# ScalarE's order within a pair, and the order of the start: transposed rows ahead of the second graph's edges, conv taps ahead of the other weights

## The edit

In each step ScalarE makes the edges of graph 0, then hT of pair i+1, then the edges of graph 1, then the adjacency copies of pair i+2. In the start stage the taps are loaded ahead of the other layer 1 weights, the small vectors are loaded from ScalarE's queue, VectorE makes both tap differences before the residual of pair 0 and norms pair 1 after it, and GpSimd makes the batch-norm and gate vectors before any root. VectorE's splits of the weights in step 0 are regrouped: `split_own` comes after `msg_b`, `split_shared` between `norm_x1` and the second mask.

```diff
--- before.py
+++ after.py
@@ -265,13 +265,11 @@
             sp.dma_start(rows[:], rows_in.unsqueeze(0).broadcast_to([P, 2, P])).then_inc(weights_in[0], 16)
             sp.dma_start(w0[:], w0_in).then_inc(weights_in[0], 16)
             load(1, 1)
-            sp.dma_start(cols[:], cols_in).then_inc(weights_in[3], 16)
-            sp.dma_start(bse[:], bse_in.unsqueeze(0).broadcast_to([P, FEATS])).then_inc(weights_in[3], 16)
+            sp.dma_start(taps[:, 1:TAPS + 1, :].rearrange("p k o -> p (k o)"), w2_in).then_inc(weights_in[2], 16)
             sp.dma_start(w_f[:, W1:W1 + P], w1_in).then_inc(weights_in[1], 16)
             sp.dma_start(w_f[:, WHH:WIH], whh_in).then_inc(weights_in[1], 16)
             sp.dma_start(w_f[:, WIH:W2].rearrange("p (c g) -> p c g", c=2), wih_in).then_inc(weights_in[1], 16)
             sp.dma_start(wms[:], wms_in).then_inc(weights_in[1], 16)
-            sp.dma_start(taps[:, 1:TAPS + 1, :].rearrange("p k o -> p (k o)"), w2_in).then_inc(weights_in[2], 16)
 
             def step(i, q):
                 if exists(i + 2):
@@ -378,7 +376,7 @@
                         if exists(n - 1):
                             pe.wait_ge(n_in_ready, n)
                         if isinstance(n, int) and n == 0:
-                            pe.wait_ge(weights_hi, 4)
+                            pe.wait_ge(weights_hi, 2)
                     if k == HALF:
                         pe.wait_ge(c1_hi_ready, 2 * n + 2)
                         if isinstance(n, int) and n == 0:
@@ -391,7 +389,7 @@
                         pe.wait_ge(cs_hi_ready, n + 1)
                         pe.wait_ge(cs_lo_ready, n + 1)
                     if k == 6 * HALF + 2 * SHARED and isinstance(n, int) and n == 0:
-                        pe.wait_ge(weights_lo, 4)
+                        pe.wait_ge(weights_lo, 5)
                     if own:
                         part, odd = run // 2, 1 - run % 2
                         at = DIFFS + ((1 - odd) * HALF + tap) * P
@@ -445,7 +443,7 @@
                 if exists(n + 1):
                     pe.wait_ge(hT_ready, n + 2)
                 if isinstance(n, int) and n == 0:
-                    pe.wait_ge(weights_lo, 5)
+                    pe.wait_ge(weights_lo, 4)
                 pe.wait_ge(msg_b_ready, n + 1)
                 product(ps_ghn, weight(WHH + 2 * P), hp, True, True).then_inc(ghn_done, 1)
                 product(ps_r, weight(WHH), hp, True, False)
@@ -540,6 +538,8 @@
         @block.scalar
         def _(act):
             act.dma_start(X[0][:], x_pairs[0]).then_inc(x_loaded[0], 16)
+            act.dma_start(cols[:], cols_in).then_inc(weights_in[3], 16)
+            act.dma_start(bse[:], bse_in.unsqueeze(0).broadcast_to([P, FEATS])).then_inc(weights_in[3], 16)
 
             def copy_adj(n, q):
 
@@ -579,16 +579,16 @@
             relu_h0(0)
             copy_adj(1, 1)
             copy_u(0)
+            act.wait_ge(weights_in[2], 16)
+            act.activation(shared_taps_hi, shared_taps, ACT.Copy).then_inc(weights_hi, 1)
+            act.wait_ge(odd_diffs_ready, 1)
+            act.activation(diffs_hi[:, 0], tap_diffs[:, 0], ACT.Copy).then_inc(weights_hi, 1)
             act.wait_ge(weights_in[1], 64)
             act.activation(w_hi[:, W1:W2], w_f[:, W1:W2], ACT.Copy).then_inc(weights_hi, 1)
-            act.wait_ge(weights_in[2], 16)
-            act.activation(shared_taps_hi, shared_taps, ACT.Copy).then_inc(weights_hi, 1)
-            relu_h0(1)
-            act.wait_ge(odd_diffs_ready, 1)
-            act.activation(diffs_hi[:, 0], tap_diffs[:, 0], ACT.Copy).then_inc(weights_hi, 1)
             act.wait_ge(even_diffs_ready, 1)
             act.activation(diffs_hi[:, 1], tap_diffs[:, 1], ACT.Copy).then_inc(weights_hi, 1)
             relu_h(0, 0)
+            relu_h0(1)
             act.wait_ge(vectors_ready, 4)
             act.wait_ge(consts_ready, 14)
 
@@ -623,12 +623,12 @@
                     act.activation(kern[:, b], ps_kernel[b].rearrange("p (m n) -> p m n", m=NT),
                                    ACT.Exp, scale=2.0).then_inc(kern_ready, 1)
                 for b in range(2):
+                    if b == 1 and exists(i + 1):
+                        relu_h(i + 1, 1 - q)
                     act.wait_ge(edges_ready, 2 * i + b + 1)
                     act.activation(edges_hi[:, b], edges[:, b], ACT.Copy).then_inc(edges_hi_ready, 1)
                 if exists(i + 2):
                     copy_adj(i + 2, q)
-                if exists(i + 1):
-                    relu_h(i + 1, 1 - q)
                 act.wait_ge(cr_ready, i + 1)
                 act.activation(xc_hi[:], cr[:], ACT.Relu).then_inc(xc_hi_ready, 1)
                 act.wait_ge(ghn_done, i + 1)
@@ -763,31 +763,32 @@
             dve.wait_ge(taps_padded, 2)
             dve.wait_ge(weights_in[2], 16)
             dve.tensor_tensor(tap_diffs[:, 0], even_taps, taps[:, 2:TAPS + 2:2, :], ALU.subtract).then_inc(odd_diffs_ready, 1)
+            dve.tensor_tensor(tap_diffs[:, 1], even_taps, taps[:, 0:TAPS:2, :], ALU.subtract).then_inc(even_diffs_ready, 1)
+            residual0(0, 0)
+            norm_x1(0, 0)
+
             norm_x(1, 1)
-            residual0(0, 0)
-            dve.tensor_tensor(tap_diffs[:, 1], even_taps, taps[:, 0:TAPS:2, :], ALU.subtract).then_inc(even_diffs_ready, 1)
-            norm_x1(0, 0)
-
-            dve.wait_ge(weights_hi, 1)
+            dve.wait_ge(weights_hi, 3)
             dve.tensor_tensor(w_lo[:, W1:WHH], w_f[:, W1:WHH], w_hi[:, W1:WHH].bitcast(F32),
                               ALU.subtract).then_inc(weights_lo, 1)
             dve.wait_ge(hT_ready, 1)
             dve.tensor_tensor(hT_lo[0][:], hT[0][:], hT_hi[0][:].bitcast(F32), ALU.subtract).then_inc(hT_lo_ready, 1)
             dve.wait_ge(vectors_ready, 4)
 
-            def split_diffs():
+            def split_own():
 
                 dve.wait_ge(weights_hi, 4)
                 for odd in (0, 1):
                     dve.tensor_tensor(diffs_lo[:, odd], tap_diffs[:, odd], diffs_hi[:, odd].bitcast(F32),
                                       ALU.subtract).then_inc(weights_lo, 1)
 
-            def split_rest():
-
-                dve.wait_ge(weights_hi, 2)
-                dve.tensor_tensor(shared_taps_lo, shared_taps, shared_taps_hi.bitcast(F32), ALU.subtract).then_inc(weights_lo, 1)
                 dve.tensor_tensor(w_lo[:, WHH:W2], w_f[:, WHH:W2], w_hi[:, WHH:W2].bitcast(F32),
                                   ALU.subtract).then_inc(weights_lo, 1)
+
+            def split_shared():
+
+                dve.wait_ge(weights_hi, 1)
+                dve.tensor_tensor(shared_taps_lo, shared_taps, shared_taps_hi.bitcast(F32), ALU.subtract).then_inc(weights_lo, 1)
 
             def mix(n, q):
 
@@ -819,7 +820,7 @@
                                   rows[:, ROW_BMSG, :].unsqueeze(1).unsqueeze(1).broadcast_to([P, 2, 2, P]),
                                   ALU.add).then_inc(msg_b_ready, 1)
                 if not exists(i - 1):
-                    split_diffs()
+                    split_own()
                 if exists(i + 2):
                     measure_x(i + 2, q)
                     combine_x(i + 2)
@@ -832,11 +833,11 @@
                 dve.wait_ge(msg_hi_ready, i + 1)
                 dve.scalar_tensor_tensor(out=msg_lo[:], in0=msg_b[:], scalar=0.0, in1=msg_hi[:].bitcast(F32),
                                          op0=ALU.max, op1=ALU.subtract).then_inc(msg_lo_ready, 1)
-                if not exists(i - 1):
-                    split_rest()
                 mask(i, q, 0)
                 if exists(i + 1):
                     norm_x1(i + 1, 1 - q)
+                if not exists(i - 1):
+                    split_shared()
                 mask(i, q, 1)
                 dve.wait_ge(phases_done, i + 1)
                 dve.wait_ge(h_shift_ready, i + 1)
@@ -919,14 +920,6 @@
             pool.affine_select(out=ident[:], in_=ident[:], compare_op=ALU.not_equal, fill=1.0, base=0,
                                pattern=[[-1, P]], channel_multiplier=1).then_inc(ident_ready, 1)
             pool.wait_ge(dve_prep, 1)
-            root_x(0)
-            root_degree(0, 0)
-            pool.wait_ge(weights_in[0], 32)
-            pool.wait_ge(xn0_ready, 1)
-            bias_x(0, 0)
-            root_x(1)
-            pool.wait_ge(deg_ready, 1)
-            root_degree(1, 1)
             pool.wait_ge(weights_in[3], 32)
 
             pool.tensor_scalar(bn_scale[:], cols[:, BN1_V:BN2_V + 1:BN2_V - BN1_V], BN_EPS, None,
@@ -948,8 +941,17 @@
             pool.wait_ge(pool_prep, 6)
             pool.tensor_scalar(gate_bias[:, 0:2], gate_bias[:, 0:2], 0.5, None, ALU.mult).then_inc(vectors_ready, 1)
             pool.tensor_scalar(gate_bias[:, 2:3], cols[:, HH_N:HH_N + 1], 0.5, None, ALU.mult).then_inc(vectors_ready, 2)
+            root_x(0)
+            root_degree(0, 0)
+            pool.wait_ge(weights_in[0], 32)
+            pool.wait_ge(xn0_ready, 1)
+            bias_x(0, 0)
+            pool.wait_ge(even_diffs_ready, 1)
```

(5 more changed lines are left out.)

## The computation

```python
h = maximum(layernorm(x), 0)                       # (32, 256, 128)
d = adj.sum(axis=1) ** -0.5
x = x + einsum(d*adj*d, h @ W0) + b0               # layer 0
h = maximum(layernorm(x), 0)
# layer 1
c  = relu(bn1(conv1x1(h.T)))
xc = relu(bn2(conv17(c)) + h.T)                    # 17 taps, 128 -> 128 channels
s  = h @ w_se.T + b_se
A  = exp(-squared_distances(s))                    # (256, 256) for each graph; mask = adj
msg = relu(h @ w_msg.T + b_msg)
nmp = (A * adj) @ msg
gi = concat(xc.T, nmp) @ w_ih.T + b_ih;  gh = h @ w_hh.T + b_hh
r, z = sigmoid(gi_r + gh_r), sigmoid(gi_z + gh_z)
n = tanh(gi_n + r * gh_n)
y = x + (1 - z) * n + z * h
```

## Where the time went without the edit

| what | value |
|---|---|
| median of three runs | 442.55 us (441.16 to 442.75) |
| the profiled execution's own time | 442.88 us |
| its span in the profile | 440.9 us |
| PE (matmul) busy | 401.8 us, 91% |
| PEld (weight load) busy | 369.5 us, 84% |
| DVE busy | 320.5 us, 73% |
| ACT busy | 233.8 us, 53% |
| POOL busy | 194.8 us, 44% |
| granted TensorE clock, mean | 0.988 |

### One profiled run, no edit

How to read it: one execution, slowest core, us unless ns; L and a number is a source line. 1 busy time by engine, 2 the same in 40 slices (tenths; PEclk the granted TensorE clock), 3 DMA queues, 4 the chain that set the end, 5 groups by cost and what they waited for, 6 DMA issues and landing times.

```text
span 440.9 us, 8151 instructions
## 1 busy us (share of the span) xinstructions
PE 401.8 (91%) x2732; PEld 369.5 (84%) x2732; DVE 320.5 (73%) x877; ACT 233.8 (53%) x517; POOL 194.8 (44%) x204
## 2 busy tenths in 40 slices
PE   7697998989989898998989899898989989899894
PEld 6687897978979797897979789797978979799792
DVE  4779497785959778595977859587785958766644
ACT  3654365654546565454655545465555546555441
POOL 3745245362534536253463625346362544634210
PEclk9998899999999999999999999999999999999998
DMA  8320021030301103030110303011030300000000
GB/s 262 139 71 2 0 58 40 1 97 0 95 0 56 39 0 95 0 95 0 57 38 0 95 0 95 0 46 49 0 95 0 95 0 26 1 13 12 1 24 24
DMA packets 26926, 19.00 MB, mean 43 GB/s; under 512 B 1440, under 2 KB 26656, under 8 KB 26784
## 3 DMA queue, kind: packets, MB, share of 16 engines
q1 hardware_dynamic: 26384, 18.56, 13.9%
q10 hardware_dynamic: 528, 0.26, 0.2%
HBM read 14.62 MB, written 4.19 MB: 43 GB/s over the span
## 4 chain that ended last, share of the span: by engine, by line
PE 40%; DVE 32%; issue 11%; ACT 9%; POOL 6%; DVEq 0%; ACTq 0%; POOLq 0%
PE psum L303 11%; PE psum L304 10%; PE psum L305 10%; DVE stats L655 5%; ACT adjT L552 5%; POOL rstd L911 5%; PE psum L405 4%; DVE X L692 4%; PE psum L362 3%; DVE xn L703 3%; DVE z_part L796 2%; DVE msg_b L818 2%; DVE edges L812 2%; DVE OUT L806 2%; ACT hT L566 2%
## 5 line engine op out<-in xcount | busy, mean ns | idle before, releaser
L958 POOL TENSOR_TENSOR h_minus_n<-hT,n_gate 128x512 f32<-128x512 f32 x15 | 19.1, 1270 | 85.0 <-ACT n_gate L575 85.0
L627 ACT ACTIVATE edges_hi<-edges 128x512 fp32r<-128x512 f32 x32 | 20.2, 632 | 58.6 <-DVE edges L812 58.6
L303 PE MATMUL psum<-hT_hi,w_hi 128*128 128x512 f32 x64 | 27.7, 432 | 20.8 <-ACT hT L566 20.8
L682 DVE TENSOR_SCALAR xn<-X,mean,scale 128x128 f32<-128x128 f32 x64 | 32.9, 573 | 17.5 <-POOL scale L901 17.4
L405 PE MATMUL psum<-c_lo,w_hi 128*128 128x256 f32 x288 | 41.3, 288 | 0.5 <-POOL c_lo L966 0.5
L405 PE MATMUL psum<-c_hi,w_hi 128*128 128x256 f32 x288 | 40.0, 292 | 1.1 <-ACT c_hi L603 1.1
L405 PEld LDWEIGHTS psum<-c_hi,w_hi 128*128 128x128 f32 x288 | 36.6, 188 | 2.1 <-ACT c_hi L603 1.3
L405 PEld LDWEIGHTS psum<-c_lo,w_hi 128*128 128x128 f32 x288 | 36.9, 190 | 0.8 <-POOL c_lo L966 0.8
L405 PE MATMUL psum<-c_hi,w_lo 128*128 128x256 f32 x288 | 37.2, 283 | 0.0
L863 DVE SCALAR_TENSOR_TENSOR rg<-tanh_r,half_ghn 128x512 f32<-128x512 f32 x16 | 11.1, 692 | 35.8 <-ACT tanh_r L642 35.8
L966 POOL TENSOR_TENSOR c_lo<-c,c_hi 128x512 fp32r<-128x512 f32 x16 | 19.3, 1208 | 39.8 <-DVE yT L799 35.3
(11 more groups left out here) (140 smaller groups left out, 1184.9 us busy)
## 6 DMA issues: line engine op xcount, KB each, us to landing
ADJ<-in_adj SPq DMA_DIRECT2D x32, 256.0 KB, 3.0
X<-in_x SPq DMA_DIRECT2D x15, 256.0 KB, 3.6
out_y<-OUT SPq DMA_DIRECT2D x15, 256.0 KB, 2.4
taps<-in_w SPq DMA_DIRECT2D x1, 1088.0 KB, 6.7
w_f<-in_wih SPq DMA_DIRECT2D x1, 384.0 KB, 4.3
X<-in_x ACTq DMA_DIRECT2D x1, 256.0 KB, 4.0
out_y<-OUT SPq DMA_DIRECT2D x2, 128.0 KB, 1.9
w_f<-in_whh SPq DMA_DIRECT2D x1, 192.0 KB, 4.0
```

Source lines behind the costliest of these rows:

```text
L303: pe.matmul(out, lh, rh, start=first, stop=False)
L627: act.activation(edges_hi[:, b], edges[:, b], ACT.Copy).then_inc(edges_hi_ready, 1)
L682: last = dve.tensor_scalar(xn0[:, t, :], X[q][:, t, :], mean0[:, t:t + 1], scale0[:, t:t + 1], ALU.subtract, ALU.mult)
```

## Forecast, written ahead of the run

TensorE was taken to set the pace in middle steps, with one steady gap, the wait for hT. 442.5 + 9.8 (fourteen later gates) - 3 (start) = 449.3, shaded to 448.5 us, range 443 to 453.

## Measured

The edit cost 5.8% of the run time.

The changed kernel takes 468.63 us (466.45 to 470.4, four runs) against 442.65 us, a ratio of 1.0585 (95% interval 1.0529 to 1.0642): 26.0 us slower. The profiled execution took 468.44 us, its span is 465.6 us.

What follows compares the result with a forecast made beforehand.

Steps and rivals of the forecast that it cites:

- The wait for hT goes: Middle step, TensorE before the gates of h: the wait for hT, 20.8 us over 14 times, disappears.
- Copies 1.1 us late, gates 0.7 us late in each step: Steps with copies: adjacency copies through xc_lo move 1.1 us, gates of xc start 0.7 us later; fourteen steps cost 9.8 us.
- the slack of 0.49 us: Middle step before the change: xc_lo ends at 229.41, TensorE takes up the gates of xc at 229.90.
- The gap of 1.5 us is turned into one of 2.2 us: Middle step, TensorE: the wait for hT is replaced by a longer wait at the gates of xc, costing 14 x 0.7 us.
- The start gains 3 us: Start stage: earlier taps and differences made in VectorE's 1.92 us idle bring first transposed rows 2.5 us sooner; estimated gain 3 us.
- The regrouped splits, put at half a microsecond either way: VectorE's regrouped weight splits, counted with the start stage: they give or take half a microsecond within the 3 us estimate.
- Part of the delay may be taken up between engines: Delay between engines: part may be absorbed, so the sum of 449.3 us is shaded to 448.5.

## Looking back

### Why the prediction was wrong: the direction and the chain held, the low clock and the start did not

The prediction said 448.5 us (443 to 453) and slower; the kernel took 468.63 us.

**The main cause** of the slowdown is a chain on which xc_lo, VectorE's low part of the conv result, stands behind work it does not need. ScalarE now makes hT of the next pair ahead of the adjacency copies; the copies start 1.1 us later, and with them GpSimd's roots, scale, VectorE's xn, and xc_lo, which VectorE takes only after xn. TensorE comes to the gates of xc early, waits 2.43 us there (34.0 us over the kernel), and in six of the 13 steps from the first n_in on its granted clock falls to 0.50 at the end of this wait. (n_in is VectorE's sum near the end of each step, the mark from which steps are measured.) With xc_lo put ahead of xn and all else as changed, the kernel took 429.45 us in place of 468.63 us, 3% below the kernel before. With ScalarE's order in the steps changed alone it took 464.52 us, 22.4 us above the kernel before.

Point by point:

- *The wait for hT goes.* Right: 20.8 us in the table of waits before, no such line after. TensorE starts the gates of h 1.7 us earlier in the step (224.54 in place of 226.26).
- *Copies 1.1 us late, gates 0.7 us late in each step.* Right. Measured from one n_in to the next, the copies, roots, xn and xc_lo are 1.11 to 1.14 us late and the gates of xc 0.78 us; 0.34 us of the slack of 0.49 us took the rest. A step at full clock grew from about 25.75 to 26.6 us; over 13 steps that is 11.2 us, where the prediction had 9.8 us for its fourteen.
- *The gap of 1.5 us is turned into one of 2.2 us.* Right in time (2.43 us), and this is the first step that failed: the longer gap was priced at its own length only. In six of the 13 steps the granted clock averages 0.94 and the step takes 28.05 us in place of 26.61. That is 6 x 1.44 = 8.6 us that the sum had no term for. With ten dummy matmuls in the gap and nothing else changed the clock stayed at 1.00, every step took 26.6 us, and the kernel 457.55 us. Of these 11.1 us, 8.6 lie in the 13 steps; 1.9 more lie in the start stage, ahead of any filler, where loads landed and the clock recovered earlier by chance. The page "TensorE: Matmul & The Clock Gate" of the Trainium skill, in its part on the HAM clock gate, says that the rate is set by how busy the engine has been recently; the trace bears that out in part, with 0.50 right behind an idle of 2.43 us in six steps and 1.00 behind the same idle in seven.
- *The start gains 3 us.* Wrong in sign: this is the second step that failed, by 7.5 us at the first n_in (4.5 us lost where 3 were to be gained). The prediction had taps loaded earlier, both tap differences made in VectorE's idle time, and the first transposed rows 2.5 us sooner. It did not follow GpSimd, whose program now has a wait for the small vectors ahead of pair 0's roots. The vectors land at about 9.1 us and take GpSimd 2.5 us more, the roots' input is there at 6.5, and the first norm starts at 14.12 us in place of 8.97. The changed start alone took 448.22 us; with the roots put ahead of the vectors again it took 443.52 us, 1.0029 times the kernel before (1.0007 to 1.0050). Even then there was no gain. Issued 2.9 us earlier, the taps landed at 14.04 us in place of 13.97, so the load was not sooner; pair 0's second norm came 0.95 us sooner, and the dummy matmuls behind it, at a clock of 0.50, took that back. The regrouped splits, put at half a microsecond either way, go with a loss in step 0: the second graph's edges start 1.5 us later, with a split of 1.22 us right ahead of them, and n_in 1.06 us later. That the split is the cause is read from the timeline; no run moved it alone.
- *Part of the delay may be taken up between engines.* Wrong: no row showed such slack beyond the half microsecond already in the sum.

Of the 24.7 us between the two spans, 4.5 lie before the first n_in (the changed start and step 0), 11.2 are the delayed chain in steps 1 to 13, 8.6 the low clock there, and 0.4 the last steps. The 4.5 us are a balance: the first norm is 5.15 us late, the clock is at 0.50 from 11.7 to 25.3 us, where before it was at 1.00, and step 0 in its turn is spared the low stretch that it had before (41.5 to 48.4 us). With the same start stage and ten dummy matmuls in each later gap the clock was low in the start for 6.8 us in place of 13.7, so part of the 4.5 us differs from one execution to the next. The forecast growth was 6.0 us. The 18.7 us missing from it are 7.5 for the start, 8.6 for the low clock, 1.4 for the size of the delay, 0.8 for the slack that was hoped for and 0.4 at the end.

The loads bear out the same. `bse`, the last of the small vectors, was issued at 1.81 us from ScalarE's queue and took 7.3 us to land, where SyncE's had issued it at 4.91 and it took 4.5: 9.1 against 9.4 us. The rows of pair 1, issued behind it at 3.86 us, landed at 11.76 in place of 8.99. The Trainium skill, in "DMA: Bandwidth & Descriptors", section "Issuing engines are not separate DMA queues", says that the same 16 engines serve all of them and another issuer saves only issue time; the trace fits this, with 0.3 us gained from an issue 3.1 us earlier.

Open is why the clock falls in each second step and not in each, since the wait is 2.4 us in both kinds.

### What to carry to other kernels

When an engine's work is reordered, follow what now comes later through every in-order engine behind it, and look for an urgent result that only stands behind late work in the program: putting it ahead (xc_lo before xn) turned a loss of 26 us into a gain of 12.7 us. It was run only on top of the changed kernel; what it gives with ScalarE's old order is not known. A wait on TensorE is to be priced twice, by its length and by the granted clock behind it. A wait for a load, put ahead of the first link of a start stage, delays the whole stage by the rest of that load and by the work put there with it (2.8 and 2.5 us here), even if the load was issued early: judge a load by when it lands.

### What the runs showed of the hardware that was not expected

- A wait of 1.5 us per step left TensorE's clock at 1.00 in steps 1 to 13 of the kernel before. One of 2.4 us at about the same place brought 0.50 for the first gates in six of the 13 steps (seven with the steps changed alone), each some 1.45 us longer. The length of the last wait does not settle it: in the start stage before, the clock stayed at 1.00 behind a wait of 3.62 us, and in the changed start with GpSimd's old order it fell to 0.50 behind a wait of 2.53 us at the same place. In step 0 of the kernel before it fell at 41.5 us, 1.1 us after a wait of 1.82 us, and stayed low for 6.8 us. Stretches of the kernel before, the one with the wait of 3.62 us and the two of step 0:

```profile
20.00:24.00 4.00, 1.22 (x11) 1.22 (x12) 1.99 (x6) 1.69 (x3) 2.77 (x2) 1.00 0.00 0
...
40.00:44.00 4.00, 2.76 (x16) 2.50 (x16) 3.31 (x6) 3.02 (x11) 2.52 (x2) 0.69 0.01 2
44.00:48.00 4.00, 3.90 (x9) 3.13 (x10) 2.83 (x6) 1.36 (x3) 2.99 (x5) 0.50 0.00 0
```

- A float32 dummy matmul of 128x128 is two instructions in the trace, 0.116 us apart at full clock. Ten of them in the wait kept the clock at 1.00 in all 13 steps and took nothing from the step.
- The taps (1088 KB), issued 2.7 us earlier in the changed kernel, took 9.8 us to land in place of 6.7 and came 0.5 us later, at 14.46 us.
